# A three-layer routed tile loop: tokens of the second half prepared inside it, results scattered to planes, and the down product with 256 moving columns

## The diff under test

- High and low weights lie side by side in blocks of 128 columns (WHL) instead of in two tensors. In the down product the high part of a hidden tile meets both in one matmul of 256 columns, and the low part meets the high weights in one of 128. VectorE adds the two halves of the 256 columns while it copies the result out.
- In each half, 12 of the 35 tiles have an expert and rows that are fixed when the kernel is built. The other 23 read a table, without a runtime bounds check, and TensorE reads four entries of it at a time.
- Of the four batches only two are prepared ahead of the tiles. The layer norm of the second runs within the last attention; batches 2 and 3 are prepared in pieces between the tiles of the first half.
- A row scattered by GpSimd carries a tag, the place that its result has in three planes of results, one for each choice; three copies of each batch's rows are made by DMA for it. GpSimd scatters each tile's result by these tags, and SyncE loads a batch's planes with three plain DMAs. Both halves are added to X at the end of the loop. The result tensors are no longer filled with zeros.

The core of the diff:

```diff
...
+        WHL = sb("WHL", [P, W_COLS // P, 2, P], F16)
+        wflat = WHL[:, :, :, :].rearrange("p c i n -> p (c i n)")
...
+        row16 = big[:, 1, 3, :].bitcast(F16).rearrange("p (t d) -> p t d", d=2 * P)
+        thrice = [a.rearrange("p (t k d) -> p t k d", k=TOP3, d=ROW) for a in
+                  (xhl[:, :, :, :].rearrange("p a b s -> p (a b s)")[:, 0:TILES * TOP3 * ROW],
+                   att[:, :, :].rearrange("p a s -> p (a s)").bitcast(F16)[:, 0:TILES * TOP3 * ROW])]
...
+        def fixed_expert(j):
+
+            if j < FIRST_OPEN:
+                return j
+            return j // 3 + 1 if j % 3 == 1 and j // 3 + 1 < E3 else None
...
+        def jobs_before(n, ring):
+
+            return sum(jobs_of(m) for m in range(n) if m % ring == (n - 1) % ring)
...
-            sp.wait_ge(pre["const"], 9)
+            sp.wait_ge(pre["const"], 10)
             for h in range(HALVES):
-                sp.dma_start(xs_d[h].rearrange("(p r) d -> p r d", p=P),
-                             bcast(zeros[:, :], 1, ROWS3 // P)).then_inc(ld["zero"], 16)
-                sp.dma_start(ys_d[h].rearrange("(p r) d -> p r d", p=P),
-                             bcast(zeros[:, :].bitcast(F32), 1, ROWS3 // P)).then_inc(ld["zero"], 16)
+                flat = xs_d[h].rearrange("(r p) d -> p r d", p=P)
+                sp.dma_start(flat[:, :, 0:2 * P], bcast(zeros[:, :], 1, FILLS)).then_inc(ld["zero"], 16)
+                sp.dma_start(flat[:, :, 2 * P:ROW], spare[:, :].bitcast(F16).rearrange("p (r d) -> p r d", d=2))\
+                    .then_inc(ld["zero"], 16)
...
-                    sp.wait_ge(s["map"], h + 1)
-                if n >= 4:
-                    sp.wait_ge(s["xs_mm"], n - 3)
+                if n >= RING:
+                    sp.wait_ge(s["xs_mm"], n - RING + 1)
+                    sp.wait_ge(s["dest"], n - RING + 1)
                 for j in range(g * GROUP, min(JOBS, (g + 1) * GROUP)):
-                    at = sp.value_load(job_row[0:1, PLACES * h + j:PLACES * h + j + 1], min_val=0, max_val=ROWS3 - P)
-                    sp.dma_start(xsort[:, n % 4, j % GROUP, :], xs_d[h][bass.ds(at, P), :])\
-                        .then_inc(xs_ld[n % 4], 16)
-
-            def store_rows(n):
-                h, g = divmod(n, GROUPS)
-                for j in range(g * GROUP, min(JOBS, (g + 1) * GROUP)):
-                    i = JOBS * h + j
-                    at = sp.value_load(job_row[0:1, PLACES * h + j:PLACES * h + j + 1], min_val=0, max_val=ROWS3 - P)
-                    sp.wait_ge(s["y"], i + 1)
-                    sp.dma_start(ys_d[h][bass.ds(at, P), :], y_out[:, i % 4, :]).then_inc(ys_st[i % 4], 16)
...
+                    e = fixed_expert(j)
+                    if e is not None:
+                        at = slice(e * SLOTS, e * SLOTS + P)
+                    else:
+                        if j == FIRST_OPEN:
+                            sp.wait_ge(s["map"], h + 1)
+                        m = PLACES * h + job_place(j)
+                        _, ats = nc.values_load_multi_w_load_instructions(
+                            job_row[0:1, m:m + 1], engines=(mybir.EngineType.SP,), min_val=0, max_val=ROWS3 - P,
+                            skip_runtime_bounds_check_because="made from counts that add up to the rows of the table")
+                        at = bass.ds(ats[0], P)
+                    sp.dma_start(xsort[:, n % RING, j % GROUP, :], xs_d[h][at, :]).then_inc(xs_ld[n % RING], 16)
+
+            def copy_rows(b):
+
+                sp.wait_ge(s["xl"], b + 1)
+                if b >= HALF:
+                    sp.wait_ge(sent[0], 16 * HTILES * TOP3)
+                for k in range(TOP3):
+                    sp.dma_start(thrice[b % 2][:, :, k, 0:2 * P], row16).then_inc(ld["rows3"], 16)
+
+            def load_planes(b):
+                h, at = b // HALF, TILES * (b % HALF)
+                for n in range(GROUPS * h, GROUPS * (h + 1)):
+                    sp.wait_ge(y_sent[n % STORES], 16 * jobs_before(n + 1, STORES))
+                if h:
+                    sp.wait_ge(s["x"], b - 1)
+                view = yp_d[h][0:PLANES, :].rearrange("(k t p) d -> p k t d", k=TOP3, p=P)
+                for k in range(TOP3):
+                    sp.dma_start(planes[b % 2][:, k, :, :], view[:, k, at:at + TILES, :]).then_inc(got[b % 2], 16)
...
+            copy_rows(0)
+            copy_rows(1)
+            for n in range(HALVES * GROUPS):
+                if n == 6:
+                    copy_rows(2)
+                if n == 8:
+                    copy_rows(3)
+                load_rows(n)
+            load_planes(0)
+            load_planes(1)
+            store(0)
+            store(1)
+            load_planes(2)
+            load_planes(3)
+            store(2)
+            store(3)
...
+                nc.gpsimd.tensor_tensor(WHL[:, here, 0, :], parts(raw[n]), parts(factor), ALU.mult)
                 pool.drain()
-                nc.gpsimd.tensor_tensor(WL[:, dst], scaled[n], WH[:, dst], ALU.subtract)\
+                nc.gpsimd.tensor_tensor(WHL[:, here, 1, :], parts(scaled[n]), WHL[:, here, 0, :], ALU.subtract)\
...
-                        pool.indirect_dma_start(xs_d[h], at, rows16[h][:, TILES * (b % HALF) + t, :], None)\
-                            .then_inc(sent[h], 16)
-            for h in range(HALVES):
-                for i in range(4):
-                    pool.wait_ge(ys_st[i], 16 * len(range(i, JOBS * (h + 1), 4)))
-                if h:
-                    pool.wait_ge(s["x"], HALF)
-                for t in range(HTILES):
-                    for k in range(TOP3):
-                        at = bass.IndirectOffsetOnAxis(ap=slot3[:, HTILES * h + t, k:k + 1], axis=0)
-                        pool.indirect_dma_start(fetched[TOP3 * t + k], None, ys_d[h], at).then_inc(got[t // TILES], 16)
+                        pool.indirect_dma_start(xs_d[h], at, thrice[b % 2][:, t, k, :], None).then_inc(sent[h], 16)
+
+            def send_result(i):
+                h, j = divmod(i, JOBS)
+                n = GROUPS * h + j // GROUP
+                pool.wait_ge(s["y"], i + 1)
+                if j % GROUP == 0:
+                    pool.wait_ge(s["dest"], n + 1)
+                pool.indirect_dma_start(yp_d[h], bass.IndirectOffsetOnAxis(ap=dest3[:, n, j % GROUP:j % GROUP + 1], axis=0),
+                                        y_out[:, n % STORES, j % GROUP, :], None).then_inc(y_sent[n % STORES], 16)
...
+            pool.wait_ge(M["x"], BATCHES)
+            tags(0)
+            pool.wait_ge(s["tags"], 1)
+            send_rows(0)
+            pool.wait_ge(A[3]["x"], BATCHES + ROUND0[3])
+            tags(1)
+            pool.wait_ge(s["tags"], 2)
+            send_rows(1)
+            for i in range(HALVES * JOBS):
+                if i == 13:
+                    send_rows(2)
+                if i == 18:
+                    send_rows(3)
+                send_result(i)
...
-                    ins.then_inc(s["down"], 1)
+                        here = 2 * (W_DOWN3 + c * P) + at
+                        mm(bank[:, 0:2 * P], h_hi[i % 2][:, tok], wflat[:, bass.ds(here, 2 * P)],
+                           start=c == 0, stop=False, skip_group_check=True)
+                        mm(bank[:, 0:P], h_lo[i % 2][:, tok], wflat[:, bass.ds(here, P)],
+                           start=False, stop=False, skip_group_check=True)
+                    mm(bank[:, 0:P], flat[:, bass.ds(at // (2 * P), 1)].to_broadcast([LO_DOWN + E3, P]), bd16[:, :],
+                       start=False, stop=True, skip_group_check=True).then_inc(s["down"], 1)
...
-                for b in range(1, BATCHES):
-                    turn_normal("f3", b)
-                    first_product("f3", b)
-                    count(b)
...
+                    for j in range(JOBS):
+                        i, n, e = JOBS * h + j, GROUPS * h + j // GROUP, fixed_expert(j)
...
+                        if e is None:
+                            m = job_place(j)
+                            if m == 0:
+                                pe.wait_ge(s["map"], h + 1)
+                            if m % 4 == 0:
+                                _, ats = nc.values_load_multi_w_load_instructions(
...
+                            at = ats[m % 4]
+                        else:
+                            at = e * 1024
+                        up(i, n, at)
+                        if j % GROUP == 1 and n + 1 < HALVES * GROUPS:
+                            turn(n + 1)
+                        late.append((i, at))
+                        if len(late) > 2:
+                            down(*late.pop(0))
+                        for b in (2, 3):
+                            if h == 0 and j == 8 * b - 10:
+                                turn_normal("f3", b)
+                            if h == 0 and j == 8 * b - 9:
+                                first_product("f3", b)
+                            if h == 0 and j == 8 * b - 4:
+                                count(b)
...
```

(224 more changed lines are left out.)

217 lines of the change are left out of this document (72 added, 145 removed).

## What the kernel has to compute

```python
def _L3_ffn_ref(x, Wg, Wup, bup, Wdown, bdown):
    D, H, E, K = 128, 512, 12, 3
    gate_logits = jnp.einsum('bsd,de->bse', x, Wg)
    topw, sel = jax.lax.top_k(gate_logits, K)
    topw = jax.nn.softmax(topw.astype(jnp.float32), axis=-1).astype(x.dtype)
    cw = jnp.einsum('bsk,bske->bse', topw, jax.nn.one_hot(sel, E, dtype=x.dtype))
    h = jax.nn.gelu(jnp.einsum('bsd,edh->ebsh', x, Wup) + bup[:, None, None, :], approximate=False)
    y = jnp.einsum('ebsh,ehd->ebsd', h, Wdown) + bdown[:, None, None, :]
    return jnp.einsum('bse,ebsd->bsd', cw, y)
...
x = x + _L3_ffn_ref(_layernorm(x, axis=-1), ...)
```

## The kernel as it stood

| what | value |
|---|---|
| time, median of 3 runs | 949.54 us (947.42 to 950.44) |
| the profiled execution | 947.67 us, span of its trace 945.4 us |
| TensorE busy | 700.9 us, 74% of the span |
| VectorE busy | 670.7 us, 71% |
| ScalarE busy | 335.3 us, 35% |
| GpSimd busy | 336.2 us, 36% |
| last attention's last add to X begins | 652.13 us |
| TensorE in 655 to 700 us | 10.40 us busy, granted clock 0.50 |
| TensorE in 725 to 800 us | 64.94 us busy, granted clock 0.91 |
| TensorE in 910 to 945 us | 0.00 us busy |

### Profiler output for the unedited kernel

The page is one execution under the profiler, slowest core; times in us unless marked ns, Lnnn a source line. Parts: engine busy times, 40 slices in busy tenths (PEclk is TensorE's granted clock), DMA queues, the critical chain, the costliest instruction groups (busy, mean ns, idle before and its releaser), DMA issues.

```text
span 945.4 us, 17968 instructions
## 1 busy us (share of the span) xinstructions
PE 700.9 (74%) x5061; PEld 456.7 (48%) x5061; DVE 670.7 (71%) x2214; ACT 335.3 (35%) x572; POOL 336.2 (36%) x361
## 2 busy tenths in 40 slices
PE   4387756676998888887999688995238888888820
PEld 3255522233655454544664255664237766776610
DVE  6988899999787888899775687786674343334512
ACT  1133312212346464543443155542024443333300
POOL 3799999910044443443000000002763000450045
PEclk9687767788599999998996589996559998899965
DMA  4322222499980000000000000000121111231022
GB/s 133 81 69 70 74 68 67 127 290 289 290 252 1 0 0 0 0 1 1 1 1 0 1 0 1 1 0 12 50 90 60 47 46 49 77 86 52 24 67 58
DMA packets 93670, 59.98 MB, mean 63 GB/s; under 512 B 7307, under 2 KB 91427, under 8 KB 93604
## 3 DMA queue, kind: packets, MB, share of 16 engines
q1 hardware_dynamic: 90532, 52.85, 19.4%
q0 software_dynamic: 3072, 6.30, 2.3%
HBM read 22.30 MB, written 36.83 MB: 63 GB/s over the span
## 4 chain that ended last, share of the span: by engine, by line
PE 37%; issue 28%; POOL 16%; POOLq 8%; DVE 7%; ACT 3%; DMA 1%; SPq 0%; DVEq 0%; ACTq 0%
POOLq L414 7%; POOL hl L430 6%; PE pb L720 6%; PE pb L721 5%; POOL WH L413 4%; PE pb L722 4%; PE pb L1135 3%; PE pb L790 2%; PE pb L809 2%; PE pb L1073 2%; POOL WL L415 2%; PE pb L800 2%; PE pb L1153 2%; POOL kbd L453 2%; PE pb L1134 1%
## 5 line engine op out<-in xcount | busy, mean ns | idle before, releaser
L430 POOL TENSOR_TENSOR hl<-big,hh 128x512 f16<-128x512 f32 x72 | 83.5, 1180 | 165.7 <-ACT hh L604 165.7
L721 PE MATMUL pb<-WH,hl 128*128 (+2 forms) x632 | 140.3, 248 | 0.0
L720 PE MATMUL pb<-WH,hh 128*128 128x128 f16 (+2 forms) x352 | 81.9, 266 | 31.9 <-POOL hl L430 20.6
L443 POOL DMA_INDIRECT xs_d<-xh,slot x24 | 23.6, 984 | 221.5 <-DVE slot L1620 214.8
L1864 DVE TENSOR_TENSOR hl<-big,hl 128x512 f16<-128x512 f32 x70 | 48.5, 693 | 66.8 <-ACT hl L647 63.9
L453 POOL DMA_INDIRECT kbd<-ys_d,slot x32 | 30.7, 960 | 165.8 <-DMA ys_d<-big 156.7
L722 PE MATMUL pb<-WL,hh 128*128 128x128 f16 (+2 forms) x352 | 80.2, 261 | 0.0
L642 ACT ACTIVATE big<-pb 128x512 f32<-128x512 f32 x70 | 41.8, 596 | 93.4 <-PE pb L722 87.9
L720 PE MATMUL pb<-xh,WH 128*128 (+1 forms) x152 | 60.2, 396 | 19.1 <-DVE xl L1427 16.5
L721 PEld LDWEIGHTS pb<-WH,hl 128*128 128x128 f16 x632 | 64.6, 102 | 10.1 <-issue 5.1
L604 ACT ACTIVATE hh<-big 128x512 f16<-128x512 f32 x72 | 44.3, 630 | 59.4 <-DVE big L1805 59.4
(11 more groups left out here) (273 smaller groups left out, 1914.7 us busy)
## 6 DMA issues: line engine op xcount, KB each, us to landing
xs_d<-zeros SPq DMA_DIRECT2D x2, 6848.0 KB, 38.9
ys_d<-zeros SPq DMA_DIRECT2D x2, 6848.0 KB, 50.8
raws<-moe_w SPq DMA_DIRECT2D x56, 192.0 KB, 2.4
hh<-xs_d SPq DMA_DIRECT2D x70, 64.0 KB, 1.8
ys_d<-big SPq DMA_DIRECT2D x70, 64.0 KB
out<-X SPq DMA_DIRECT2D x4, 256.0 KB, 2.4
X<-x SPq DMA_DIRECT2D x1, 768.0 KB, 9.2
aw<-attw SPq DMA_DIRECT2D x1, 704.0 KB, 7.6
```

Source lines behind the costliest of these rows:

```text
L430: nc.gpsimd.tensor_tensor(hl[:, j, at + c, :], big[:, j, at + c, :], hh[:, j, at + c, :], ALU.subtract).then_inc(s["split"], 1)
L720: mm(dst, sh, mh, start=start, stop=False)
L721: mm(dst, sl, mh, start=False, stop=False)
```

## Forecast, written ahead of the run

Three stretches behind the last attention were taken to lie on the path to the end, with TensorE pacing the loop. Savings of 11 (start), 28 (loop) and 22 us (end) sum to 61, giving 887 us, range 873 to 903.

## On the chip

Change in run time: -7.9%.

The changed kernel takes 875.49 us (median of 4 runs, 868.9 to 877.57) against 949.99 us before (4 runs, one more than in the table of before): a ratio of 0.9209, 95% interval 0.9157 to 0.9261. It is 74.5 us faster. The profiled execution took 876.1 us, with a span of 874.3 us, 71.1 us shorter than that of before.

What follows compares the result with a forecast made beforehand.

Steps and rivals of the forecast that it cites:

- Start: Last attention to first up product: batches 2 and 3 no longer routed first, tiles begin near 694, 11 us less.
- Loop: The 70 tiles, paced by TensorE at 2.85 us each: cheaper down products, reads and addresses, minus added work, net 28 us less.
- 27 us for the down product: Tile loop: nine matmuls and fewer addresses take about 0.85 us instead of 1.24, 70 times 0.38, 27 us less.
- 12 for cheaper reads: Tile loop: TensorE stands still 1.50 us at each of 18 table reads; 12 cheaper reads save about 12 us.
- 4 for constant addresses: Tile loop: constant addresses save some 4 us more.
- 15 against: Tile loop: about 7 us of transposes and routing moved in, and some 8 us of waiting for VectorE.
- Work that moves into the loop: Tile loop: transposes and routing add about 7 us, waiting for VectorE preparing two batches between tiles some 8 us.
- End: Last tile's store to last add, 37 us: one scatter, six plain loads and adds take about 15, 22 us less.
- The strongest way to a slower end: GpSimd's scatters hold back results and second-half tiles, slower weight cuts delay early layers: near 960 us; slower overall 0.03.
- Clock: Whole kernel: some further gain beyond the 61 us may come from a better clock, no size given.

## Looking back

### Why the prediction was right, and which sizes were off

The kernel was forecast at 887 us and took 875.49, so the direction and the range held. Of 61 us forecast, 74.5 came.

Main cause of the outcome: TensorE has less instruction work in the tile loop, which took 41.0 us less. Putting back the old down product, the checked reads and the register addresses together lengthened the changed kernel's loop by 48.8 us and its time to 925.35 us. That this work acts through TensorE's queue of instructions is read from the gaps between matmuls and the stops; the profile doesn't show the queue. Nothing else that was changed is worth as much; the end of the kernel comes next with 22.5 us. No run put the old start or the old end back alone: their shares are read from the two profiles.

- **Start, 11 us forecast.** Right. With two of four batches routed ahead of the tiles instead of all four, the stretch from the last attention's last add to the first up product fell from 53.2 to 42.2 us. Most of what is left of it is GpSimd's 24 scatters, one each 1.27 us, and a load.
- **Loop, 28 us forecast: the step that was mis-sized.** It came to 41.0 us. The sum had 27 us for the down product, 12 for cheaper reads, 4 for constant addresses, and 15 against. The down product's 27 was wrong in its mechanism too. It took a down product of 1.24 us as the cost of the old form and gave the new one, with nine matmuls and fewer addresses, about 0.85, a fixed saving of 0.38 us in each of 70 tiles. But the 1.24 us held gaps between matmuls: in an undisturbed tile of the kernel before, the same 13 matmuls took 0.84 us, and the whole tile 1.82 us, against 1.81 in the changed kernel. With the old form put back alone the loop grew by 5.1 us, not 27. The sum also added the three changes of TensorE's program as if each had a price of its own. Alone they cost 5.1, 7.0 and 8.3 us to undo, together 48.8. The reading that fits this is one queue that all three load: with slack in it one more burden hides, with none it shows. By the same reading, taking the bounds check out of the kernel before (18 reads) shortened its loop by 20.6 us, while putting it into the changed kernel (12 reads) lengthened that loop by only 7.0 us. The 12 us for cheaper reads was thus too low and the 27 us for the down product's form too high; that the sum still came near is partly luck.
- **Work that moves into the loop, 15 us forecast.** About 7.9 us, by the kernel with the old down product, checked reads and register addresses all put back: its loop took 206.6 us where that of before took 198.7. So about half of what was forecast hid behind other work. Of the 157.8 us of the changed kernel's loop a gap of 11.2 us between two up products at the seam of the halves remains; sending batch 3's rows three results sooner cut it to 5.95 us, so it was GpSimd's row of scatters that it waited for.
- **End, 22 us forecast.** Right, 22.5 us: 41.3 to 18.8. Twenty-four gathers, one each 1.26 us, gave way to the last tiles' scatters and six plain loads.
- **The strongest way to a slower end, GpSimd as the brake.** It did not come about. Inside the loop GpSimd held TensorE back only at the seam of the halves. Splitting the weights into their new places costs it 985 ns for 946 in the low part, 825 ns as before in the high part, and the early layers show no loss: in profiled executions with the new weight cuts the last attention's last add began at 645.2 to 655.6 us, with the old cuts at 650.4 and 652.1.
- **Clock, "some more" forecast.** In 785 to 850 us the granted clock rose from 0.88 to 1.00. Before, TensorE had stopped for about 1.5 us at every fourth tile; with unchecked reads alone, and stops of at most 0.5 us, it was 1.00 too. The clock is little of the 41 us. Take the kernel before in groups of four tiles, from the first up product behind one table read to the first behind the next. Two neighbours (start and end, us, busy times as above, then the granted clock):

```profile
825.84:837.03 11.19, 9.68 (x112) 7.62 (x113) 4.40 (x11) 4.45 (x7) 8.75 (x9) 1.00 0.37 101
837.03:848.49 11.46, 9.94 (x112) 8.29 (x113) 4.47 (x11) 4.45 (x7) 4.82 (x6) 0.85 0.29 79
```

Without the first group, eight groups of four tiles at a granted clock of 1.00 took 11.25 us on average, and seven at 0.85 took 11.43. With the group of three tiles at 0.81 there are eight such groups, which makes an estimate of 1.5 us for the clock (eight times 0.18). Every period of 1.82 us in the kernel before begins right behind a stretch of lower clock, like the undisturbed one at 808.80: the granted clock was 0.57 in 804 to 808 us. That fits the queue: it got a lead while the matmuls were slow, and most of the loss came back.

A queue that can get a lead over the matmuls stays the author's reading. The runs fit it: a checked read of four values came with a stop of about 1.5 us in the kernel before, where by this reading the queue had no lead, and with one of 0.6 us on average when the check was put into the changed kernel, where it had. Register work is not free beside it: with register addresses in every tile of the changed kernel a tile took 2.05 us on average, against 1.82 us.

### What to carry to other kernels

When TensorE runs many short matmuls with addresses from registers, look at the gaps between their starts and at the stops named "issue", and find one undisturbed period of the same work in the trace: here it was 1.82 us where the mean was 2.84 us, with the same matmuls, so the columns were not the limit. Putting the instruction work back, the old down product with it, took 48.8 us of the changed kernel's loop. Then try to take out bounds checks (20.6 us of the loop of before) and to make what addresses you can constants (8.3 us to undo in the changed kernel). Tiles with constant addresses stand among the others here; that this gives the queue a lead is the author's reading, and no run tried another order. Judge such steps by undoing them together as well as one by one: the same three came to 20.4 us alone and to 48.8 us together. Where results go to places known in advance, try to scatter them as they arise: here the end fell from 41.3 to 18.8 us when nothing was gathered piece by piece there any more.

### What the runs showed that was not expected

- The bounds check of one read of four values is most of a stop of 1.5 us. It is eight instructions by the pages (17,968 before, 17,824 with 18 reads unchecked), in the trace four FUSED_REGOPS and four SEQ_ASSERT, and in the stop that ends at 759.75 they run from 758.44 to 759.55. Without it 16 stops in the loop of before took 5.5 us instead of 18 with 28.6.
- A copy of 128 values out of PSUM takes VectorE 284 ns; the sum of two halves of 256 takes 417 ns. Though it comes 70 times, TensorE waited for it only 2.0 us in the whole loop.
- The fill of the sorted rows in DRAM, with rows of 516 bytes, 4 of them a tag written apart, and in another order of rows, took 64.5 us to landing for 6,912 KB, where rows of 512 bytes took 38.9 us for 6,848 KB. Packets under 512 bytes rose from 7,307 to 34,571. Which of these differences made it slower was not tried; no engine waits for it here.
